# Reordering the slot of a four-layer token tower on one Trainium2 chip: a product to GpSimd, an epsilon to VectorE, other orders on VectorE and TensorE

**Profiler page.** How to read it: one execution, slowest core, us unless ns; L and a number is a source line. 1 busy time by engine, 2 the same in 40 slices (tenths; PEclk the granted TensorE clock), 3 DMA queues, 4 the chain that set the end, 5 groups by cost and what they waited for, 6 DMA issues and landing times.

```text
span 208.0 us, 4484 instructions; the slowest of 8 cores (207.1 to 208.0 us)
## 1 busy us (share of the span) xinstructions
PE 186.6 (90%) x1540; PEld 154.5 (74%) x1540; DVE 169.8 (82%) x502; ACT 130.4 (63%) x362; POOL 78.8 (38%) x150
## 2 busy tenths in 40 slices
PE   0059998999999999889999999999999999999993
PEld 0055454666998897268888988888998899899892
DVE  3999999999999956799999999649599766656434
ACT  4999999278999996498889888753602113001000
POOL 4889000454555434468774655401200200300200
PEclk9999999999999999999999999999999999999999
DMA  4999994300000009999996412460233623323502
GB/s 80 290 302 330 296 303 158 104 0 3 3 3 0 5 0 281 287 235 165 192 189 119 79 38 25 92 114 2 37 69 95 67 43 101 49 55 102 85 16 101
DMA packets 8166, 23.47 MB, mean 113 GB/s; under 512 B 848, under 2 KB 3792, under 8 KB 7248
## 3 DMA queue, kind: packets, MB, share of 16 engines
q0 software_dynamic: 2736, 12.51, 29.5%
q1 hardware_dynamic: 5408, 10.69, 17.1%
HBM read 21.10 MB, written 2.10 MB: 112 GB/s over the span
## 4 chain that ended last, share of the span: by engine, by line
PE 58%; DVE 21%; ACT 13%; issue 3%; POOL 1%; DMA 1%; DVEq 0%; POOLq 0%
ACT kt L659 9%; PE psum L1480 8%; PE psum L1479 8%; PE psum L1481 8%; PE psum L1401 8%; PE psum L1408 7%; PE psum L1231 3%; PE psum L1318 3%; DVE far_d L900 2%; DVE tab_d L900 2%; PE psum L1517 2%; PE psum L1388 2%; DVE ex L786 2%; PE psum L1417 1%; PE psum L1443 1%
## 5 line engine op out<-in xcount | busy, mean ns | idle before, releaser
L1479 PE MATMUL psum<-wbh,xh 128*128 128x324 f32 (+3 forms) x96 | 33.4, 348 | 0.0
L1480 PE MATMUL psum<-wbl,xh 128*128 128x324 f32 (+3 forms) x96 | 32.7, 340 | 0.0
L1481 PE MATMUL psum<-wbh,xl 128*128 128x324 f32 (+3 forms) x96 | 32.6, 340 | 0.0
L659 ACT ACTIVATE kt<-psum 64x128 f32<-64x128 f32 x62 | 24.2, 390 | 0.9
L482 POOL TENSOR_TENSOR much_d<-much_d 128x480 f32<-128x480 f32 x15 | 18.1, 1209 | 17.0 <-DVE fine_d L336 17.0
L1318 PEld LDWEIGHTS psum<-much_d,fine_d 128*64 128x64 f32 x512 | 16.2, 138 | 6.3 <-POOL much_d L482 3.4
L1408 PE MATMUL psum<-w,hid 128*128 128x128 f32 x128 | 20.0, 288 | 0.0
L333 DVE TENSOR_TENSOR much_d<-psum,far_d 128x512 f32<-128x512 f32 (+1 forms) x32 | 19.9, 661 | 0.1
L520 POOL TENSOR_TENSOR rs<-ve,powers 128x1 f32<-128x1 f32 x32 | 17.3, 551 | 6.4 <-ACT ve L688 6.3
L336 DVE TENSOR_TENSOR fine_d<-tab_d 128x448 f32<-128x448 f32 x32 | 19.4, 646 | 0.0
L1481 PEld LDWEIGHTS psum<-wbh,xl 128*128 128x128 f32 x96 | 18.1, 188 | 1.6
(11 more groups left out here) (263 smaller groups left out, 451.8 us busy)
## 6 DMA issues: line engine op xcount, KB each, us to landing
wraw<-wcat_t SPq DMA_DIRECT2D x4, 1160.0 KB, 15.0
wbl<-wcat_t POOLq DMA_DIRECT2D x8, 580.0 KB, 7.6
wbh<-wcat_t POOLq DMA_DIRECT2D x3, 1160.0 KB, 11.1
w<-w_t SPq DMA_DIRECT2D x2, 1024.0 KB, 25.0
h<-bbase_in POOLq DMA_DIRECT2D x4, 512.0 KB, 6.3
out<-h SPq DMA_DIRECT2D x6, 162.0 KB, 4.5
out<-h SPq DMA_DIRECT2D x4, 188.0 KB, 2.5
winm<-win_t SPq DMA_DIRECT2D x1, 512.0 KB, 6.7
```

Of the source, the lines that this page charges most:

```text
L659: ins = a(dst, src, ACT.Copy)
L1479: mm(dst, xh[:, u, k, :], wbh[:, k, o:o + n], start=(k == 0), stop=False)
L1480: mm(dst, xh[:, u, k, :], wbl[:, k, o:o + n], start=False, stop=False)
L1481: return mm(dst, xl[:, u, k, :], wbh[:, k, o:o + n], start=False, stop=(bank == 4 and k == A - 1))
```

**Starting point.**

| what | value |
|---|---|
| time, median of 3 runs | 209.89 us (209.66 to 229.35) |
| the profiled execution: time, span of the slowest core | 209.78 us, 208.0 us |
| spans of the eight cores | 207.1 to 208.0 us |
| granted TensorE clock | 0.997 to 1.0 on every core |
| busy, share of the span | TensorE 90%, VectorE 82%, ScalarE 63%, GpSimd 38% |
| the tower on the page's slowest core | from about 82 to 131 us |
| one issue of a weight DMA on GpSimd | 0.87 us |

**Reference program.**

```python
def sconv(x, phazor_c, last_conv_c):
    r = jnp.abs(phazor_c)
    p = jnp.tanh(r) * jnp.exp(1j * jnp.angle(phazor_c))
    prog = p[None, :] ** jnp.arange(L, dtype=jnp.float32)[:, None]
    filt_fft = jnp.fft.fft(prog, n=2 * L, axis=0)
    x_fft = jnp.fft.fft(x.astype(jnp.complex64), n=2 * L, axis=1)
    conv = jnp.fft.ifft(filt_fft[None] * x_fft, axis=1)[:, :L]
    conv = conv + last_conv_c[None, None, :] * prog[None] * p[None, None, :]
    return conv.real.astype(x.dtype)

def body(h, p):                       # four layers, h is (batch, 128 tokens, 128)
    l1w, l1b, pr, pi, lr, li, scl, l2w, l2b, w1, b1_, w2, b2_ = p
    y = jax.nn.silu(layernorm(h, l1w, l1b))
    y = sconv(y, pr + 1j * pi, lr + 1j * li)
    h = h + y * scl
    y = layernorm(h, l2w, l2b)
    y = jax.nn.silu(jnp.einsum('bld,fd->blf', y, w1) + b1_)
    y = jnp.einsum('blf,df->bld', y, w2) + b2_
    return (h + y, None)

h = _L0_tok_ref(...)
h = h + _L0_attn_ref(_layernorm(h), ...)      # projection in, the four layers, norm, projection out
h = h + _L0_ffn_ref(_layernorm(h), ...)       # base matmul + top-2 routed low-rank experts
```

**Modification.** GpSimd computes the product with the cosine, ahead of the one with the sine. VectorE adds the epsilon of the first norm (ScalarE keeps that of the second). On VectorE the two scans stand together, the first normalisation behind them, then the sine part's product, the second normalisation, and the cosine part's product. TensorE executes two outer products instead of one ahead of the first transpose, and transposes the sine part ahead of the cosine part. Line numbers of the listing above are those of before.

```diff
--- before.py
+++ after.py
@@ -513,6 +513,9 @@
                 if k is not None:
                     c, lay, u = seqs[k]
                     pool.wait_ge(t_s[0], k + 1)
+
+                    wait(pool, t_sc, k - 1)
+                    tt(uc[:, u], act_s[:, u], cos_t[:, lay], ALU.mult).then_inc(t_uc, 1)
                     wait(pool, t_ss, k - 1)
                     tt(us[:, u], act_s[:, u], sin_t[:, lay], ALU.mult).then_inc(t_us, 1)
                 for n, w in normed(stage):
@@ -682,10 +685,11 @@
                 nc.scalar.copy(wbh[:, k], wraw[:, k]).then_inc(w_hi[0], 1)
                 negate(k, 0, 4)
             def slot(t, stage):
-                for n, w in normed(stage):
-                    act.wait_ge(t_mv[w], n + 1)
-                    wait(act, t_rs[w], n - 1)
-                    a(ve[:, n % 2, w:w + 1], mv[:, n % 2, w, 1:2], ACT.Copy, bias=EPS).then_inc(t_ve[w], 1)
+                n = stage[2]
+                if n is not None:
+                    act.wait_ge(t_mv[1], n + 1)
+                    wait(act, t_rs[1], n - 1)
+                    a(ve[:, n % 2, 1:2], mv[:, n % 2, 1, 1:2], ACT.Copy, bias=EPS).then_inc(t_ve[1], 1)
                 k = stage[3]
                 if k is not None:
                     c, lay, u = seqs[k]
@@ -1022,45 +1026,44 @@
 
             def slot(t, stage):
                 k = stage[1]
+                if stage[0] is not None and (t == 0 or t >= C):
+                    statistics(stage[0], 0)
                 if stage[0] is not None:
-
-                    if t == 0 or t >= C:
-                        statistics(stage[0], 0)
                     aggregate(stage[0], 0)
                 if stage[2] is not None:
                     statistics(stage[2], 1)
-                if k is not None:
-                    c, lay, u = seqs[k]
-                    if k == 0:
-                        dve.wait_ge(s_turned, len(ON_TENSOR))
-                    dve.wait_ge(t_s[0], k + 1)
-                    tt(uc[:, u], act_s[:, u], cos_t[:, lay], ALU.mult).then_inc(t_uc, 1)
+                if stage[0] is not None:
+                    n = stage[0]
+                    dve.wait_ge(t_mv[0], n + 1)
+                    wait(dve, t_rs[0], n - 1)
+                    ts(ve[:, n % 2, 0:1], mv[:, n % 2, 0, 1:2], EPS, None, ALU.add).then_inc(t_ve[0], 1)
                 if stage[2] is not None:
                     aggregate(stage[2], 1)
                 if k is not None:
+                    c, lay, u = seqs[k]
                     modulus = cols[:, 6, lay:lay + 1].broadcast_to([P, H])
                     dve.wait_ge(t_uc, k + 1)
 
                     wait(dve, t_conv, k - 1)
                     v.tensor_tensor_scan(scan_c[:, u], modulus, uc[:, u], cols[:, 12, lay:lay + 1], ALU.mult,
                                          ALU.add).then_inc(t_sc, 1)
+                    dve.wait_ge(t_us, k + 1)
+                    v.tensor_tensor_scan(scan_s[:, u], modulus, us[:, u], cols[:, 13, lay:lay + 1], ALU.mult,
+                                         ALU.add).then_inc(t_ss, 1)
                 if t == LAST_PAIR0 + 1:
                     front_statistics(0)
                 if stage[0] is not None:
                     normalise(stage[0], 0)
                 if k is not None:
-                    dve.wait_ge(t_us, k + 1)
-                    v.tensor_tensor_scan(scan_s[:, u], modulus, us[:, u], cols[:, 13, lay:lay + 1], ALU.mult,
-                                         ALU.add).then_inc(t_ss, 1)
+                    if k == 0:
+                        dve.wait_ge(s_scaled, NL)
+                    dve.wait_ge(t_ss, k + 1)
+                    tt(scan_s[:, u], scan_s[:, u], scaled_t[:, 1, lay], ALU.mult).then_inc(t_ms, 1)
                 if stage[2] is not None:
                     normalise(stage[2], 1)
                 if k is not None:
-                    if k == 0:
-                        dve.wait_ge(s_scaled, NL)
                     dve.wait_ge(t_sc, k + 1)
                     tt(scan_c[:, u], scan_c[:, u], scaled_t[:, 0, lay], ALU.mult).then_inc(t_mc, 1)
-                    dve.wait_ge(t_ss, k + 1)
-                    tt(scan_s[:, u], scan_s[:, u], scaled_t[:, 1, lay], ALU.mult).then_inc(t_ms, 1)
                 if t == LAST_PAIR0 + 1:
                     front_norm(0)
                 if t == LAST_PAIR0 + 2:
@@ -1422,7 +1425,7 @@
 
                         pe.wait_ge(t_hid, FC * NL * C)
                         front_wout(1)
-                    outer(last, (0,))
+                    outer(last, (0, 1))
                 if t == 0:
                     late_means(LATE_AHEAD)
                 if stage[0] is not None:
@@ -1430,17 +1433,17 @@
                 if t == 0:
                     late_means(LATE_BEHIND)
                 if last is not None:
-                    outer(last, (1, 2, 3))
+                    outer(last, (2, 3))
                 if stage[2] is not None:
                     turned(stage[2], 1)
                 if k is not None:
 
                     c, lay, u = seqs[k]
+                    pe.wait_ge(t_ms, k + 1)
+                    mm(psum[:, STREAM[c], 0:D], scan_s[:, u], ident[:], start=False, stop=False, is_transpose=True,
+                       skip_group_check=True)
                     pe.wait_ge(t_mc, k + 1)
-                    mm(psum[:, STREAM[c], 0:D], scan_c[:, u], ident[:], start=False, stop=False, is_transpose=True,
-                       skip_group_check=True)
-                    pe.wait_ge(t_ms, k + 1)
-                    mm(psum[:, STREAM[c], 0:D], scan_s[:, u], ident[:], start=False, stop=True, is_transpose=True,
+                    mm(psum[:, STREAM[c], 0:D], scan_c[:, u], ident[:], start=False, stop=True, is_transpose=True,
                        skip_group_check=True).then_inc(t_conv, 1)
                 if t == 1:
                     late_means(LATE_LAST)
```

**Effect.** Change in run time: +1.2%.

The changed kernel takes 212.37 us (median of 6 runs, 211.46 to 213.18) against 209.88 us for the kernel before on the same chip: ratio 1.0125, 95% interval 1.0109 to 1.0142, so 2.5 us slower. The profiled execution took 211.46 us with a span of 209.4 us on its slowest core.

The account below looks back on a forecast made before the run. The prediction took a loop through VectorE and TensorE, no engine alone, to bound a settled slot of 2.93 us. Its terms, 0.39 - 0.05 - 0.09 - 0.22, gave +0.03 us a slot, +0.4 us over 13; it forecast 210.0 us, range 208.2 to 211.5.

Parts of the forecast that it names:

- Its own sum: Tower: +0.03 us a slot over some 13 settled slots, +0.4 us in all.
- The start and end of the pipeline I leave at zero: First and last slots of the tower: the change was taken to cost or win nothing there.
- +0.03 us a slot: Settled slot of the tower: normalisation and transpose 0.25 us later, less 0.22 us of outer-product passes.
- the first normalisation 0.25 us later: VectorE, settled slot: second scan ahead costs 0.39 us, less 0.05 won ahead of the first scan and 0.09 of waiting.
- 0.22 us of that made good: TensorE, settled slot: two outer products instead of three behind the first transpose, 0.22 us taken out.
- won ahead of the first scan: VectorE, settled slot: cosine product leaves, one-column epsilon add comes in, aggregate still waits for statistics; only 0.05 us won.
- the 0.09 us of waiting for the reciprocal root: VectorE, settled slot: about 0.09 us of the first normalisation's 0.47 us behind the cosine scan is waiting, won back.
- the one named: Settled slot: loop of VectorE's normalised tile, TensorE's transpose, the outer products behind it, the next statistics on VectorE.
- VectorE's queue was the limit: Settled slots, strongest way to faster: removed 0.2 us comes back nearly whole, 0.15 us in each of 13 slots, 208.0 us.
- GpSimd late with its powers by 0.15 us in each slot: Tower slots, the opposite way, slower: GpSimd's powers come 0.15 us late in each slot, giving 212 us.

**Why the prediction was wrong.**

It forecast 210.0 us, 208.2 to 211.5; the time was 212.4. Its own sum gave 210.3 (+0.4 us), and the forecast lay a little below it.

In this part a settled slot is one of the tower's slots in which all stages of the pipeline are under way, and the fill is the stretch from the first normalisation of the tower to its first hidden product, in which they are not.

**The main cause.** The changed kernel is 2.5 us slower mostly because of the first slots of the tower, where the pipeline fills. The fill grew from 7.14 to 7.65 us, and TensorE, idle for more of it, had its granted clock halved right behind it on some cores of nearly every execution. With the three first slots alone in their old order the kernel took 210.75 us and no core's clock fell; with the changed schedule kept and eight needless products on TensorE in the fill it took 211.10 us, and no core's clock fell. So of about 2.6 us (the changed kernel, run again, took 212.47), some 1.4 are the clock (by the medians; 0.9 by the ratios, with some 0.5 us of uncertainty), 0.5 the longer fill itself, 0.4 the settled slots; what is left is within that uncertainty. The one execution of the changed kernel in which no core's clock fell took 211.46 us.

**"The start and end of the pipeline I leave at zero": this step failed.** In the fill few units are under way, and the queues that a settled slot hides lie open. The second unit's first normalisation starts at 86.68 instead of 86.20 us, because the sine scan stands in front of it and because its power stands behind both products on GpSimd; both end within 0.03 us of each other. With the cosine product alone put back on VectorE it was still 0.36 us late, so GpSimd's queue is worth only 0.12 of the 0.48 us. The chain of waits after the change runs through this normalisation, its transpose and its activation. The prediction summed VectorE's queue for a settled slot only, and gave no reason for the zero.

**The clock was not in the range.** It was at 1.00 throughout the tower in the trace of before, and the prediction has no term for a fall. Before, TensorE was busy 1.39 and 1.06 us of the stretches 86 to 88 and 88 to 90 us, after the change 1.15 and 0.74. On a core where it fell, the granted clock went to 0.5 (1.2 GHz) between 88 and 90 us and was back at 1.0 (2.4 GHz) only after 96 us, in the densest matmuls of the tower: the first two groups of hidden products were 4.70 us apart instead of 2.92. By the Trainium skill's page "TensorE: Matmul & The Clock Gate", section "What's actually happening", "the default state is throttled, and activity releases the throttle", in two states; the trace agrees with 0.50 and 1.00, and with a clock that returns while TensorE is busy. The same section has the moment of the release vary from run to run. What varied here is whether the clock fell at all: on other cores of the same execution, with the same instructions, it stayed at 1.0. Since the time is that of the slowest of eight cores, it is enough that one of them falls: in 11 of the 12 compared executions of the changed kernel at least three cores showed a mean of 0.992 or less, in none of the 12 of the kernel before that have their clocks on record did one show less than 0.996. What exactly in the fill the chip counts as activity stays open. The same page, in its part on PE-mode transposes, says that these don't count in the way matmuls do; the added products were plain matmuls, and no run here tells the two kinds apart.

**The settled slot came out at the forecast size, in part by luck.** Forecast were +0.03 us a slot, measured +0.036 (2.967 against 2.931). The forecast had the first normalisation 0.25 us later, and 0.22 us of that made good by the two passes of an outer product that no longer stand behind its transpose. The 0.25 us came out (from the second statistics to the first normalisation VectorE takes 1.24 us, before 0.99), though not term by term: 0.12 us was won ahead of the first scan and not 0.05, and of the 0.09 us of waiting for the reciprocal root hardly anything came back, as the root now stands behind two products on GpSimd. The normalisation is then just in time, and the first transpose starts one pitch behind the pass ahead of it, before and after. The trace has the 0.035 us in a term that the prediction lacks: with two outer products ahead of the first transpose, the second one waits for ScalarE's second activation of the hidden layer, and its first pass takes 310 ns instead of 275. It did so too with the normalisation back between the scans, where the normalisation ended 0.45 us ahead of its transpose. That the two are of one size is luck; whether the slot would be shorter without the longer pass is open, as the normalisation had nothing to spare.

The loop that held the slot before was not the one named either. The prediction closed it through VectorE and the statistics. The chain of waits before goes through hidden products, eight outer passes and two transposes on TensorE, and from the second transpose to the next hidden products TensorE's own work and ScalarE's activation end within 0.03 us of each other, 0.82 us before and after the change. TensorE was busy 17.44 of 17.59 us of six slots. So taking 0.2 us from VectorE's queue had little to win.

**The ways that the prediction named beside it.** One was that VectorE's queue was the limit and 2 us would come back: VectorE's busy time in six slots went from 16.93 to 16.30 us, and the slots got longer. The other, GpSimd late with its powers by 0.15 us in each slot, gave 212 us and so lies next to the measured time. That nearness is luck: the settled slots are longer by 0.036 us each, not by 0.15.

**What the experiments' own theories missed.** Putting the normalisation back between the scans made the kernel 4.0 us slower (216.51 us), and doing that with the cosine product on VectorE too made it 1.3 us slower (213.73 us), where both were expected to win. The sine part's product stood right behind the scan that it needs and ahead of the second normalisation; the two normalisations were then about 1.04 us apart instead of 0.72 before, and the second one feeds the hidden products. With the cosine product still on GpSimd, VectorE in some slots also waited 0.38 us for the power. So the parts of the change depend on each other: the scans side by side are what makes "sine part first" cheap.

**What to carry to other kernels.**

Cost a reordering in the settled slots and again in the first and last ones, where a wait is hidden by nothing. Where TensorE is half idle ahead of a dense stretch, treat its clock as part of the estimate: half a microsecond less work there, over 4 us, cost about 1.4 us behind it, and eight needless products took that back. Find the engine whose own row closes the loop, before counting what a neighbour is relieved of. And when the sum comes out, look in the trace whether its terms did: here the 0.035 us a slot stood in a pass for which nothing was forecast.

**What the runs showed of the hardware.**

- The granted clock fell without a long pause of TensorE: the longest in the fill after the change was 1.3 us (88.74 to 90.04), and the stretch of 2 us around it was still 0.74 us busy. Behind the fill of before, with 1.39 and 1.06 us busy from 86 to 88 and from 88 to 90 us, it never fell in 12 executions. With the normalisation between the scans and the cosine product on VectorE it fell on a core with 1.17 and 1.10 us, and stayed up on another with 1.17 and 1.11.
- The fall came in steps. Over the 12 compared executions of the changed kernel a core's span was 208.3 to 209.6 us at a mean clock of 0.996 and more, 209.2 to 210.8 at 0.99, 210.5 to 211.1 at 0.984.
- An outer product's weight load started 0.05 us behind the end of the activation that it needs. Placed where it had to wait for that, its first pass took 310 ns instead of 275; with a transpose ahead of it, which filled the wait, it took 275.
- GpSimd's power of one column took 608 ns on the mean in the settled slots where it followed a product at once, against 547 ns where it had waited for its input; its product of 128x128 took 450 ns, VectorE's 275 ns.
